# Scattering the token rows to their expert slots, with plain tile loads in place of gathers

### Which function is being tuned?

```python
gate_logits = jnp.einsum('bsd,de->bse', inputs, gate_kernel)
weights, selected_experts = jax.lax.top_k(gate_logits, TOPK)          # TOPK = 2, E = 8
weights = jax.nn.softmax(weights.astype(jnp.float32), axis=-1).astype(dtype)
...
sorted_hidden = jnp.take(rep, sort_idx, axis=0)                       # rows in order of expert
...
intermediate = jax.nn.silu(layer_1) * layer_2                         # 128 -> 512, twice
layer_3 = _gmm(intermediate, wo, onehot)                              # 512 -> 128
unsort = jnp.take(layer_3, jnp.argsort(sort_idx), axis=0)
combined = unsort * jnp.ravel(weights)[:, None]
```

### What was edited?

x2_dram grows from 2,048 to 8 x 2,048 rows, one range for each expert. SyncE first fills it with 8 copies of x, so that no row is unset. The store in token order goes; instead GpSimd scatters each batch's x2 rows to the places that the table entries go to, 4 more scatters of 128 rows for each batch, directly behind those of the table. A small matmul gives the address of each tile, and SyncE loads a tile as 128 rows in one piece, at an address that it reads from SBUF. The gathers on GpSimd go, and the buffers of the tiles become 7.

```diff
-XG, AHEAD = 8, 6
+XG = 7
...
-        x2_dram = nc.dram_tensor("x2_dram", [T, D], F32, kind="Internal").ap()
+        x2_dram = nc.dram_tensor("x2_dram", [NE * T, D], F32, kind="Internal").ap()
...
# sync_program, after the initial fill of table_dram and ahead of the k_dram writes
+            for e in range(NE):
+                SY.dma_start(x2_dram.rearrange("(e p t) d -> e p (t d)", e=NE, t=NT)[e],
+                             A["x"].rearrange("b s d -> (b s d)").rearrange("(p n) -> p n", p=P)).then_inc(a["rows_clear"], 16)
...
-            def split_x2(b):
-                q.wait_ge(s["x2"], TPS * (b + 1))
-                SY.dma_start(x2_dram.rearrange("(p t) d -> p t d", t=NT)[:, TPS * b:TPS * b + TPS, :],
-                             x2[:, TPS * b:TPS * b + TPS, :]).then_inc(a["x2_out"], 16)
...
# sync_program, after the load of the table
+            q.wait_ge(s["exp_mm"], NPAIR)
+            q.wait_ge(a["x2_out"], 16 * B * TOPK * TPS)
+            q.wait_ge(s["steps_v"], TILES_AT)
+            for i in range(SLOT_TILES):
+                tile_at = SY.value_load(tiles_at[0:1, i:i + 1], min_val=0, max_val=(NE * LT - 1) * P)
+                q.wait_ge(s["xg_t"], i - XG + 1)
+                SY.dma_start(xg[:, i % XG, :], x2_dram[bass.ds(tile_at, P), :]).then_inc(a[f"g{i % XG}"], 16)
...
# tensor_program, slots_of_experts
+                TE.matmul(bank(1)[:, 1:1 + SLOT_TILES], tile_rows.to_broadcast([P, P]), to_slots, start=True, stop=True).then_inc(s["steps_pe"], 1)
...
# vector_program, place_chosen and slots_of_experts
+                q.wait_ge(a["x2_out"], 16 * TOPK * TPS * (b - 1))
...
+                V.tensor_copy(tiles_at[:, :], bank(1)[:, 1:1 + SLOT_TILES]).then_inc(s["steps_v"], 1)
...
# pool_program, place_chosen, after the 4 scatters to table_dram
+                q.wait_ge(a["x2_out"], 16 * TOPK * TPS * b)
+                q.wait_ge(a["rows_clear"], ROWS_ALL)
+                for i in range(TOPK * TPS):
+                    G.indirect_dma_start(x2_dram[:, :], bass.IndirectOffsetOnAxis(ap=place_u[:, b % 2, i:i + 1], axis=0),
+                                         x2[:, TPS * b + i % TPS, :], None).then_inc(a["x2_out"], 16)
...
-            def gather(i):
-                q.wait_ge(s["steps_v"], GATHER_ROWS)
-                q.wait_ge(s["xg_t"], i - XG + 1)
-                q.wait_ge(a["x2_out"], 16 * B)
-                G.indirect_dma_start(
-                    xg[:, i % XG, :], None, x2_dram[:, :],
-                    bass.IndirectOffsetOnAxis(ap=gather_i[:, i:i + 1].bitcast(U32), axis=0)).then_inc(a[f"g{i % XG}"], 16)
```

More of the change, by code:

```diff
@@ L75 @@
 (ROPE_CS, W_O_MIX, A_LOG), N_MIX = columns(2 * TPS * 2 * ROPE, 2 * D, NH)
-(CAUSAL, BELOW, ABOVE, EXPERT_OFFSET, W_Q, W_O, B_O, D_SKIP, RMS_W, GATE, MASK, LIMIT, CODES, SPARE, IOTA), N_REST = columns(
-    P, P, P, P, D, D, D, NH, 2, NE, NE, 1, B * TOPK * TPS, SLOT_TILES, SLOT_TILES)
+(CAUSAL, BELOW, ABOVE, EXPERT_OFFSET, W_Q, W_O, B_O, D_SKIP, RMS_W, GATE, MASK, LIMIT, CODES, SPARE, IOTA, TILE_ROWS), N_REST = columns(
+    P, P, P, P, D, D, D, NH, 2, NE, NE, 1, B * TOPK * TPS, SLOT_TILES, SLOT_TILES, 1)
 Y_RING = 6
@@ L228, in expert_order @@
 def expert_order():
-    for i in range(AHEAD):
-        yield "gather", i
     for i in range(TURNED_AHEAD):
@@ L234, in expert_order @@
     for i in range(SLOT_TILES + DOWN_LAG):
-        if i + AHEAD < SLOT_TILES:
-            yield "gather", i + AHEAD
         if i < SLOT_TILES:
@@ L249 @@
 ONE_SET, SP_IN, DT_READY, A_READY, AV_ZERO = 1, 2, 3, 4, 5
-USED, TO_SLOTS, GATHER_ROWS, EXPERT_AT, SCATTER_ROWS, WGT_SET = 7, 8, 9, 10, 11, 12
+USED, TO_SLOTS, TILES_AT, EXPERT_AT, SCATTER_ROWS, WGT_SET = 7, 8, 9, 10, 11, 12
 SP_EXP, SP_LN, NEG_A_EXP, CS_SET, DEC_SET, WGT_EXP = 1, 2, 3, 4, 7, 8
-SUMS_MM, CS_T, USED_MM, SLOTS_MM, AT_MM, GAPS_MM = 1, 2, 5, 6, 7, 8
+SUMS_MM, CS_T, USED_MM, TILES_MM, SLOTS_MM, AT_MM, GAPS_MM = 1, 2, 5, 6, 7, 8, 9
 SIGNALS = (
@@ L266 @@
     "rows0 rows1 rows2 rows3 ctx_g0 ctx_g1 w_first w_kv w_rest init_dram cs_out cs0 cs1 cs2 cs3 kw0 kw1 kr0 kr1 kr2 kr3 qw0 qw1 "
-    "qr0 qr1 qr2 qr3 mr0 mr1 mr2 mr3 x2_out e0 e1 e2 e3 slots0 slots1 table_in g0 g1 g2 g3 g4 g5 g6 g7 "
+    "qr0 qr1 qr2 qr3 mr0 mr1 mr2 mr3 x2_out e0 e1 e2 e3 slots0 slots1 table_in g0 g1 g2 g3 g4 g5 g6 rows_clear "
     "y_out0 y_out1 y_out2 y_out3 y_out4 y_out5 out_done"
@@ L292, in build @@
         wq, wo, bo, d_skip, rms_w, gate = (rest[:, c] for c in (W_Q, W_O, B_O, D_SKIP, RMS_W, GATE))
-        of_expert, limit, spare_rows, iota = (rest[:, c] for c in (MASK, LIMIT, SPARE, IOTA))
+        of_expert, limit, spare_rows, iota, tile_rows = (rest[:, c] for c in (MASK, LIMIT, SPARE, IOTA, TILE_ROWS))
         x_in = sb("x_in", [P, NT, D])
@@ L380, in build @@
         slot_tile = sb("slot_tile", [P, 1])
-        gather_i = sb("gather_i", [P, SLOT_TILES], I32)
+        tiles_at = sb("tiles_at", [P, SLOT_TILES], U32)
         slot_w = sb("slot_w", [P, 3, SLOT_TILES])
@@ L444, in build @@
         INIT = 16 * 3
+        ROWS_ALL = 16 * NE
         MAX_ROWS = 16
@@ L566, in sync_program @@
             stages = dict(keys_values=keys_values, query=query, load_keys=load_keys, load_queries=load_queries,
-                          maxima_out=maxima_out, split_x2=split_x2, load_weights=load_weights, sums=sums, load_sums=load_sums)
+                          maxima_out=maxima_out, load_weights=load_weights, sums=sums, load_sums=load_sums)
             for order in (front_order, middle_order):
@@ L1188, in slots_of_experts @@
                                 ALU.is_equal, ALU.mult).then_inc(s["steps_v"], 1)
+                q.wait_ge(s["steps_pe"], TILES_MM)
+                V.tensor_copy(tiles_at[:, :], bank(1)[:, 1:1 + SLOT_TILES]).then_inc(s["steps_v"], 1)
                 q.wait_ge(s["steps_pe"], SLOTS_MM)
-                own.step(V.tensor_scalar(gather_i[:, :], bank(2)[:, 0:SLOT_TILES], -1.0, None, ALU.add))
                 own.step(V.scalar_tensor_tensor(slots, bank(2)[:, 0:SLOT_TILES], 0.0, spare_rows, ALU.is_equal, ALU.mult))
                 own.step(V.tensor_single_scalar(slot_w[:, 1, :], bank(2)[:, 0:SLOT_TILES], float(T), ALU.is_le))
-                own.settle()
-                V.tensor_single_scalar(gather_i[:, :], gather_i[:, :], T - 1, ALU.bitwise_and).then_inc(s["steps_v"], 1)
                 q.wait_ge(s["steps_pe"], AT_MM)
                 V.tensor_copy(weights_at[:, :], bank(3)[:, 0:SLOT_TILES]).then_inc(s["steps_v"], 1)
+                own.settle()
                 V.scalar_tensor_tensor(scatter_u[:, :], bank(2)[:, 0:SLOT_TILES], -1.0, slots,
@@ L1603, in pool_program @@
                     middle[stage](*at)
-            experts = dict(gather=gather, down=down)
+            experts = dict(down=down)
             for stage, *at in expert_order():
@@ L1639, in shape_constants @@
               (MASK, i // LT == np.arange(NE)[None, :]), (LIMIT, P * (i % LT)),
-              (CODES, NT * i + 1 + row_of.reshape(1, -1)), (SPARE, PAIRS + 1 + i + P * (slot % Y_RING)), (IOTA, same * slot)]
+              (CODES, NT * i + 1 + row_of.reshape(1, -1)), (SPARE, PAIRS + 1 + i + P * (slot % Y_RING)), (IOTA, same * slot), (TILE_ROWS, P * i)]
     inv = (1.0 / np.float32(10000.0) ** (np.arange(0, ROPE, 2, dtype=np.float32) / np.float32(ROPE))).astype(np.float32)
```

### What does the profiler show before the change?

How to read it: one execution, slowest core, us unless ns; L and a number is a source line. 1 busy time by engine, 2 the same in 40 slices (tenths; PEclk the granted TensorE clock), 3 DMA queues, 4 the chain that set the end, 5 groups by cost and what they waited for, 6 DMA issues and landing times.

```text
span 494.3 us, 7835 instructions
## 1 busy us (share of the span) xinstructions
PE 369.9 (75%) x2473; PEld 250.3 (51%) x2473; DVE 307.5 (62%) x778; ACT 229.5 (46%) x455; POOL 244.3 (49%) x309
## 2 busy tenths in 40 slices
PE   3997689888777788887576969416899888889900
PEld 2765456654434454443233434214777777778800
DVE  3656345677688878888988373512455555555635
ACT  2775443223576564647364643002454454445604
POOL 3722676343454414244747483537255655554316
PEclk9997555555689877969675555556899999999965
DMA  8822305444242404071223220011011111111052
GB/s 288 294 97 67 108 21 159 140 132 110 60 120 48 129 3 130 4 214 46 79 95 90 90 76 12 12 44 48 23 38 44 38 43 38 39 39 33 29 186 85
DMA packets 40311, 41.42 MB, mean 84 GB/s; under 512 B 5040, under 2 KB 34032, under 8 KB 40272
## 3 DMA queue, kind: packets, MB, share of 16 engines
q1 hardware_dynamic: 35888, 34.06, 22.9%
q0 software_dynamic: 3520, 5.25, 4.0%
q10 hardware_dynamic: 864, 1.61, 0.9%
HBM read 26.91 MB, written 13.73 MB: 82 GB/s over the span
## 4 chain that ended last, share of the span: by engine, by line
PE 49%; DVE 23%; issue 8%; POOL 6%; ACT 5%; another core or an unknown queue 5%; DMA 3%; DVEq 0%; POOLq 0%; ACTq 0%; SPq 0%
PE banks L886 8%; DVE nm L1080 8%; PE banks L910 5%; PE banks L794 4%; PE banks L694 4%; PE banks L746 4%; DVE topf L1142 3%; PE banks L617 3%; PE banks L911 3%; PE banks L714 2%; PE banks L898 2%; POOL table_dram L1552 2%; PE banks L805 2%; PE banks L737 1%
## 5 line engine op out<-in xcount | busy, mean ns | idle before, releaser
L1380 ACT ACTIVATE probs_all<-banks 128x1024 f32<-128x1024 f32 x64 | 65.5, 1023 | 65.1 <-PE banks L746 62.3
L1080 DVE TENSOR_REDUCE nm<-banks 128x4 f32<-128x1024 f32 x64 | 78.0, 1219 | 13.8 <-PE banks L737 12.8
L886 PE MATMUL banks<-w_split,scores_in 128*128 x234 | 66.6, 421 | 0.7 <-ACT scores_in L1419 0.7
L1577 POOL DMA_INDIRECT y_dram<-avT,scatter_u x39 | 38.2, 979 | 51.3 <-DVE avT L1229 46.8
L746 PE MATMUL banks<-scores_in 32*128 32x256 f32 x256 | 41.8, 411 | 18.6 <-DVE nm L1080 16.6
L794 PE MATMUL banks<-probs_all,vals 128*9 128x256 f32 x512 | 53.5, 500 | 2.0 <-DVE avT L1096 1.6
L910 PE MATMUL banks<-w_split,scores_in 128*128 x156 | 40.4, 336 | 12.8 <-ACT scores_in L1431 10.4
L886 PEld LDWEIGHTS banks<-w_split,scores_in 128*128 128x128 f32 x234 | 42.7, 196 | 8.9 <-issue 1.2
L1570 POOL DMA_INDIRECT scores_in<-x_dram,gather_i x39 | 37.4, 959 | 18.0 <-issue 11.6
L737 PE MATMUL banks<-scores_in 32*128 32x256 f32 x256 | 41.7, 412 | 5.0 <-DVE nm L1080 4.8
L746 PEld LDWEIGHTS banks<-scores_in 32*128 32x128 f32 x256 | 26.0, 245 | 36.9 <-DVE nm L1080 25.8
(11 more groups left out here) (212 smaller groups left out, 791.9 us busy)
## 6 DMA issues: line engine op xcount, KB each, us to landing
scores_in<-k_dram SPq DMA_DIRECT2D x32, 128.0 KB, 2.8
scores_in<-q_dram SPq DMA_DIRECT2D x32, 128.0 KB, 3.2
ctx_in<-in_L_ffn_w SPq DMA_DIRECT2D x16, 256.0 KB, 2.7
cs_wide<-cs_dram SPq DMA_DIRECT2D x14, 256.0 KB, 3.7
k_dram<-split_qk SPq DMA_DIRECT2D x8, 256.0 KB, 2.5
q_dram<-split_qk SPq DMA_DIRECT2D x8, 256.0 KB, 2.2
ctx_in<-in_L_ffn_wo SPq DMA_DIRECT2D x8, 256.0 KB, 2.7
x_in<-in_x SPq DMA_DIRECT2D x4, 256.0 KB, 5.3
```

Source lines behind the costliest of these rows:

```text
L886: m = TE.matmul(bank(2 * slot + j), xT[:, i % XT, xh, :], all_weights[:, c + j * FF:][:, bass.ds(expert_at[i], FF)], start=n == 0, stop=n ...
L1080: V.tensor_reduce(most, maxima_of(n).rearrange("p (j k q) -> p j k q", j=2, k=TPS), AX_X, ALU.max, negate=True).then_inc(s["nmax"], 1)
L1380: C.activation(probs(n).rearrange("p j k q -> p (j k q)"), EXPS, ACT.Exp, scale=SCALE).then_inc(s["probs"], 1)
L1577: G.indirect_dma_start(y_dram[:, :], bass.IndirectOffsetOnAxis(ap=scatter_u[:, i:i + 1], axis=0), y_slot[:, i % Y_RING, :], None).then_inc ...
```

### How long did it take before?

| what | us |
|---|---|
| time, median of 3 runs | 498.11 (495.84 to 498.9) |
| the profiled execution: its time, its span | 495.72, 494.3 |
| TensorE matmul busy over the span | 369.9 (75%) |
| VectorE busy | 307.5 (62%) |
| GpSimd busy | 244.3 (49%) |
| ScalarE busy | 229.5 (46%) |
| GpSimd on the 39 gathers, 39 y scatters, 32 table scatters | 37.4, 38.2, 31.6 |

### What was expected?

Two stretches were to decide, the opening's SyncE queue and the route from attention to the experts, with TensorE limiting the expert stage. 498 + 22 + 8.5 = 528.5 us; predicted 530 us, range 514 to 550.

### Faster or slower?

The kernel now needs 4.8% more time.

The changed kernel takes 521.06 us (median of 10 runs, 517.94 to 525.95) against 496.92 us before (10 runs on the same chip, 494.17 to 501.61): a ratio of 1.048, 95% interval 1.0444 to 1.0516. The profiled execution spans 522.1 us against 494.3 us, 27.9 us more.

A forecast was written before the change was run, and what follows sets the result against it.

The forecast's parts named there:

- the opening: Start of the kernel, first of two stretches said to decide: ScalarE and the projections stand still for about 22 us.
- the fills in front of the key writes: Opening, SyncE queue: 8.4 MB of x2_dram fills at 385 GB/s delay the k_dram write and ScalarE's third split_qk 22 us.
- Eight more scatters ahead of the last table scatter: Attention to experts: x2 scatters of batches 5 and 6 on GpSimd, 8 x 1.26, add 10 us.
- The last four scatters overlap the table's return and save 1.5 us: Attention to experts: scatters 5.0, landing 2.1, plain load 2.4 make 9.5 us against 11.0 us, saving 1.5 us.
- the old route: Before the change, attention to experts: 11.0 us from the last table scatter's issue (326.59) to the gather's landing (337.62).
- Taking 39 gathers off GpSimd in the expert stage is worth little, I think, as TensorE limits it.: Expert stage: removing the gathers gains little because TensorE limits it; no gain entered in the sum.
- The strongest way to the other side: Fills delay no k_dram writes; relieved GpSimd speeds expert loop beyond the scatters' cost: about 492 us; chance of faster 0.04.

### Why was the prediction right in sum and wrong in several of its parts?

The forecast was 530 us (514 to 550) and the time is 521 us. That the sum came so close is luck in part. By the traces the change costs 28.0 us where the forecast had 30.5: the opening is 6 us worse than forecast, 7.4 us in the middle were not counted, a saving of 1.5 us did not come, and against these stands a gain of 17.9 us in the expert stage that was put at nothing.

**The main cause: the fills in front of the key writes.** The forecast said that the eight copies of x, 8.4 MB on SyncE's queue ahead of the k_dram writes, would hold ScalarE's third split up by 22 us. It was held up by 25.8 us (20.99 to 46.80 us), since in the stall the DMA engines moved between 262 and 421 GB/s rather than the 385 GB/s assumed. The rest of the opening then took 27.6 us rather than 25.5: TensorE had stood idle, its granted clock fell to 0.50, the lower of its two levels (1.2 of 2.4 GHz), and was not back at 1.00 before the stretch from 60 us. Together the opening is 28.0 us longer. With the same fills issued later on the same queue, and nothing else changed, the kernel took 495.86 us, 0.9937 of the kernel before (0.9877 to 0.9997), where the change as made is at 1.048. So the place of the fills, not their bytes, is what makes the change a loss: without it the rest of the change comes out level or a little ahead. The mechanism was right and the term 6 us too small. That run moves the fills in time as well as in the queue, so that another queue at the same early moment is not tried by it; that they hold up what stands behind them on this queue is read from the trace, where the key write took 25.18 us to land instead of 2.4.

**Eight more scatters ahead of the last table scatter.** Forecast 10 us (8 x 1.26), measured 9.1 us: the stretch from batch 5's first table scatter to the end of the last went from 20.6 to 29.7 us. Right.

**The last four scatters overlap the table's return and save 1.5 us.** They overlap, but nothing is saved: 9.2 us from the end of the last table scatter to the first turned tile, against 9.0. The scatters ended and landed about as forecast (7.3 us from the last table scatter's start, forecast 7.1), but SyncE then needs 1.4 us, from 378.8 to 380.2, to read the first address and issue the load, a term that the sum left out; and the forecast's 11.0 us for the old route was read at the landing of the second gathered tile, while the first was turned 1.1 us before that.

**Not forecast: the middle, 7.4 us.** From batch 0's first table scatter to batch 5's, the stretch is 121.7 us (121.0 with the fills later) against 114.4 us before and 115.2 to 117.3 us in the runs without x2 scatters. The forecast counted the x2 scatters only at the end. In the middle GpSimd now runs eight in a row where it ran four. In the timeline after, around batch 4:

```profile
326.28 0.79 PE L750 MATMUL banks<-scores_in 32*128 32x256 f32 x4
...
328.90 0.95 POOL L1563 DMA_INDIRECT x_dram<-x_in,place_u  x1 [0.30 <-issue]
...
329.86 1.02 ACT L1386 ACTIVATE probs_all<-banks 128x1024 f32<-128x1024 f32 x1 [3.94 <-remote]
329.88 1.28 POOL L1575 TENSOR_TENSOR w_split<-ctx_in,w_split 128x512 fp32r<-128x512 f32 x1
...
331.18 0.33 SPq L557 DMA_DIRECT2D ctx_in<-in_L_ffn_w  x1
...
333.91 0.63 ACT L1415 ACTIVATE w_split<-ctx_in 128x512 fp32r<-128x512 f32 x1 [3.02 <-DMA ctx_in<-in_L_ffn_w]
```

The weight split (L1575) stands behind the scatters; the next weights are loaded into its buffer only when it is done, and ScalarE, which has the exponentials of attention to do, waits 3.02 us for them. Ahead of that it waited 3.94 us while the scatters ran, for a score matmul (L750) that had ended at 327.07 us by the profile, 2.8 us before the exponential started. That is the same sign as in the expert stage, a hand-over of TensorE that comes late during an unbroken run of indirect transfers, and it recurs. The waits of the changed kernel from 221 to 343 us, where "remote" marks a signal that came over 1.5 us after its matmul's end (us in total, times, longest):

```profile
ACT probs_all L1386 <- remote: 18.1, 4, 5.0
DVE rec L1107 <- remote: 15.3, 5, 4.2
```

These are four waits of ScalarE's exponentials and five of VectorE, and with three more of VectorE (5.4 us) twelve late hand-overs of TensorE. The same stretch of the kernel before, with four scatters in a row, has none. How the 7 us divide between the late hand-overs and the wait for weights was not tried.

**The step that failed: "Taking 39 gathers off GpSimd in the expert stage is worth little, I think, as TensorE limits it."** It is worth 18 us: 134.9 us for the 39 tiles before, 117.0 after, and 479.17 us (0.9608 of before) for the whole kernel when only the plain loads are put in. TensorE was not the limit before: it was busy for about 17.7 of 20 us at 3.36 us a tile, and for 20.00 of 20 at 2.84 us a tile. What held the loop was not the gathered data: with the plain loads and the gathers both in place, and the gathers' rows unread, a tile took 3.39 us again and the kernel 502.81 us. It was not just GpSimd having a second job: with an arithmetic operation of 1.05 us in the place of each gather a tile took 2.84 us and the kernel 474.84 us. With a second scatter in that place a tile took 3.65 us. So two indirect transfers to a tile slow the loop, and what can be seen of it with the gathers is that ScalarE takes up TensorE's product about 1.6 us late in every second tile, 0.8 to 1.0 us after a transfer of an unbroken run has ended. Why that hand-over is late stays open; each of these three runs with a second job was made once. With the gaps of 0.30 us behind its transfers, GpSimd was taken for 2.5 us of a tile with the gathers and for about 2.1 us with the arithmetic, so that a part of the effect that comes from sheer occupancy is not ruled out; but by the trace no wait of another engine in the loop ends on anything that GpSimd does.

The strongest way to the other side, fills that delay nothing and a faster expert loop, was given as 492 us: its second half came true, its first did not, and with the fills moved to where they delay nothing the kernel is at 495.86 us.

### What carries over to other kernels?

Bulk initial fills belong at a place in the queue where no short transfer with a waiting engine stands behind them: here 8.4 MB cost 27 us by their place alone. Another queue was not tried. Count what a new transfer delays at every place where it is issued, not only at the end of the chain. And price a stage by what its period would be without the engine that leaves it, not by the busiest engine's share: 88% busy hid 15% of the loop.

### What was not expected of the hardware?

Indirect transfers issued back to back by GpSimd went with late hand-overs from TensorE to other engines that have no data in common with them: 1.5 to 1.6 us to ScalarE at one in two tiles of the expert stage before, and 2.1 to 4.6 us to ScalarE and VectorE in the middle of the changed kernel, where eight scatters run in a row (by the ends that the profile gives the matmuls). One indirect transfer to a tile did nothing of the kind (copies within 0.04 us of the matmul's end, in all 39 tiles of the changed kernel and of the run with the plain loads alone).
